# The front of an audio tower in another order of TensorE's work

## The edit

The second weight product moves from behind the centring to a place ahead of it. The centring writes to other banks. The own batch's transposes are done after the centring of batch 6 instead of after that of batch 7, with ScalarE's and VectorE's parts for them moved one batch forward. The values start before the first landmark sums, the keys of the first four batches stand around the second landmark sums and the first convolution behind them; the engines that keep results follow that order. The squares of the positions and the load of `pack_d` change places too. No arithmetic is added or removed.

```diff
--- before.py
+++ after.py
@@ -57,6 +57,8 @@
 ZR = 4
 VLOADS = 8
 XLOADS = (slice(0, 1), slice(1, 2), slice(2, 4), slice(4, 6), slice(6, 8))
+YTAFTER = 6
+DBANK = (2, 3, 6, 7, 0, 1, 2, 3)
 WARMERS = 3
 OUT1 = (3, 7, 4)
 CPL = CHUNKS // VLOADS
@@ -271,8 +273,8 @@
                 sp.dma_start(win[:, b, :], win_in[:, b, :]).then_inc(s[f"ld_x{k}"], 16)
             sp.dma_start(wqkt[:], wqkt_in).then_inc(s["ld_qk"], 16)
             sp.dma_start(pack_b[:], pack_b_in).then_inc(s["ld_b"], 16)
+            sp.dma_start(pack_d[:], pack_d_in).then_inc(s["ld_d"], 16)
             sp.dma_start(pack_c[:], pack_c_in).then_inc(s["ld_c"], 16)
-            sp.dma_start(pack_d[:], pack_d_in).then_inc(s["ld_d"], 16)
             sp.dma_start(rows[:], rows_in.partition_broadcast(P)).then_inc(s["ld_rows"], 16)
             for i in range(TILES):
                 sp.wait_ge(s["fin"], i + 1)
@@ -309,34 +311,31 @@
             pe.wait_ge(s["ld_qk"], 16)
             pe.wait_ge(s["relu"], 2)
             head_products(0, PAIRS, 0)
+            pe.wait_ge(s["relu"], 6)
+            head_products(4, 0, PAIRS)
 
 
             pe.wait_ge(s["ld_b"], 16)
             for b in range(B):
-                k = (b + 2) % 8
                 pe.wait_ge(s["hn_a" if b % 2 and b < 6 else "hn_v"], b // 2 + 1 + (b == 7))
+                if b in (4, 5):
+                    pe.wait_ge(s["g_evac"], b - 3)
                 if b >= 6:
-                    pe.wait_ge(s["g_evac"], b - 5)
+                    pe.wait_ge(s["d_evac"], b - 5)
                 for i in range(TILES):
-                    mm = pe.matmul(bank[k][R, cols(i)], ht[:, b, tile(i)], centre, start=True, stop=True)
+                    mm = pe.matmul(bank[DBANK[b]][R, cols(i)], ht[:, b, tile(i)], centre, start=True, stop=True)
                 mm.then_inc(s["d_mm"], 1)
-
-
-            pe.wait_ge(s["d_evac"], 2)
-            for i in range(TILES):
-                t = pe.transpose(bank[3][R, cols(i)], ht[:, 0, tile(i)], ident)
-            t.then_inc(s["plain_mm"], 1)
-            pe.wait_ge(s["pos_sq"], 2)
-            pe.wait_ge(s["ones_set"], 1)
-            pe.matmul(bank[3][:, TILES * P:], ones[:], possq[:], start=True, stop=True).then_inc(s["p2_mm"], 1)
-            pe.wait_ge(s["yn_done"], 1)
-            for i in range(TILES):
-                t = pe.transpose(bank[2][:, tile(i)], yn[R, i, :], ident[R, R])
-            t.then_inc(s["yt_mm"], 1)
-
-
-
-            pe.wait_ge(s["pads"], 4)
+                if b == YTAFTER:
+                    pe.wait_ge(s["d_evac"], 5)
+                    for i in range(TILES):
+                        t = pe.transpose(bank[0][R, cols(i)], ht[:, 0, tile(i)], ident)
+                    t.then_inc(s["plain_mm"], 1)
+                    pe.wait_ge(s["yn_done"], 1)
+                    for i in range(TILES):
+                        t = pe.transpose(bank[6][:, tile(i)], yn[R, i, :], ident[R, R])
+                    t.then_inc(s["yt_mm"], 1)
+
+
             def landmark_sums(g, k):
                 pe.wait_ge(s["fold_done"], g + 1)
                 for n in range(TWOS * TILES):
@@ -356,17 +355,17 @@
                 pe.wait_ge(s["d_evac"], freed)
                 pe.matmul(bank[k][R, :], y[:, tile(i)], wv, start=True, stop=True).then_inc(s["v_mm"], 1)
 
-            head_products(4, 0, PAIRS)
-            pe.wait_ge(s["d_evac"], 8)
-            landmark_sums(0, 1)
             pe.wait_ge(s["ld_c"], 16)
+            pe.wait_ge(s["pads"], 4)
             pe.wait_ge(s["y_evac"], 1)
-            values(0, 6, 5)
-            landmarks_turned(0, 1)
-            values(1, 7, 6)
-            landmark_sums(1, 2)
-            values(2, 0, 7)
-            landmarks_turned(1, 2)
+            values(0, 1, 6)
+            landmark_sums(0, 7)
+            values(1, 2, 7)
+            landmarks_turned(0, 7)
+            values(2, 6, 3)
+            pe.wait_ge(s["pos_sq"], 2)
+            pe.wait_ge(s["ones_set"], 1)
+            pe.matmul(bank[0][:, TILES * P:], ones[:], possq[:], start=True, stop=True).then_inc(s["p2_mm"], 1)
 
             def convolve(p, k):
                 for i in range(TILES):
@@ -392,25 +391,27 @@
                 mm.then_inc(s["sim2_mm"], 1)
 
 
+            pe.wait_ge(s["lm_done"], 1)
+            pe.wait_ge(s["g_evac"], 4)
+            landmark_keys(0, 0)
+            pe.wait_ge(s["d_evac"], 8)
+            landmark_sums(1, 3)
+            landmark_keys(0, 1)
+            landmarks_turned(1, 3)
             pe.wait_ge(s["v_evac"], TILES)
-            convolve(0, 7)
+            landmark_keys(0, 2)
+            landmark_keys(0, 3)
+            convolve(0, 1)
             pe.wait_ge(s["lm_done"], 2)
-            pe.wait_ge(s["g_evac"], 4)
-            for p in range(PAIRS):
-                if p == 3:
-                    pe.wait_ge(s["conv_evac"], 1)
-                landmark_keys(0, p)
             landmark_keys(1, 0)
             pe.wait_ge(s["a_evac_a"], 2)
             pe.wait_ge(s["a_evac_v"], 2)
-            pe.wait_ge(s["z_evac"], 2)
+            pe.wait_ge(s["conv_evac"], 1)
             for hd in range(HEADS):
                 mm = pe.matmul(bank[1][half(hd), cols(hd // 2, M)], landmarks[:, 0, :], big_a[:, 0, hd, :],
                                start=True, stop=True)
             mm.then_inc(s["own_mm"], 1)
             landmark_scores(0, 2)
-            pe.wait_ge(s["h_sum"], 1)
-            pe.wait_ge(s["p2_done"], 1)
             landmark_scores(1, 3)
             for p in range(1, PAIRS):
                 landmark_keys(1, p)
@@ -424,6 +425,8 @@
             own_keys(range(4))
             pe.wait_ge(s["a_evac_a"], 4)
             pe.wait_ge(s["a_evac_v"], 4)
+            pe.wait_ge(s["h_sum"], 1)
+            pe.wait_ge(s["p2_done"], 1)
             landmark_scores(2, 0)
             pe.wait_ge(s["own_exp"], 1)
             landmark_scores(3, 1)
@@ -733,20 +736,20 @@
 
             for b in range(B):
                 act.wait_ge(s["d_mm"], b + 1)
-                act.activation(d[R, cols(b, TILES), :], bank[(b + 2) % 8][R, 0:TILES * P].rearrange("p (i c) -> p i c", c=P),
+                act.activation(d[R, cols(b, TILES), :], bank[DBANK[b]][R, 0:TILES * P].rearrange("p (i c) -> p i c", c=P),
                                ACT.Copy).then_inc(s["d_evac"], 1)
-                if b == 2:
+                if b == 1:
                     act.wait_ge(s["var"], 1)
                     act.activation(r1_root[R, 0:TILES], var128[R, 0:TILES], ACT.Sqrt, bias=eps[R, 1:2],
                                    scale=(1 + EPS) / P).then_inc(s["own_root"], 1)
                     act.activation(r0[R, :], var128[R, 0:TILES], ACT.Sqrt, bias=eps[R, 0:1], scale=1 / P)\
                         .then_inc(s["own_root"], 1)
-                if b == 5:
+                if b == 6:
                     factor_roots(0)
-            act.wait_ge(s["yt_mm"], 1)
-            act.wait_ge(s["ld_a"], 16)
-            act.activation(y[:, LEAD:LEAD + T], bank[2][:, LEAD:LEAD + T], ACT.Identity, bias=beta, scale=gamma)\
-                .then_inc(s["y_evac"], 1)
+                if b == YTAFTER:
+                    act.wait_ge(s["yt_mm"], 1)
+                    act.activation(y[:, LEAD:LEAD + T], bank[6][:, LEAD:LEAD + T], ACT.Identity, bias=beta, scale=gamma)\
+                        .then_inc(s["y_evac"], 1)
 
             def keep_sums(g, k):
                 act.wait_ge(s["z_mm"], g + 1)
@@ -758,13 +761,12 @@
                 act.activation(vb[R, i, :], bank[k][R, :], ACT.Copy).then_inc(s["v_evac"], 1)
 
             head_products_kept(2)
-            keep_sums(0, 1)
+            keep_values(0, 1)
             factor_roots(1)
+            keep_sums(0, 7)
+            keep_values(1, 2)
             head_products_kept(3)
-            keep_values(0, 6)
-            keep_sums(1, 2)
-            keep_values(1, 7)
-            keep_values(2, 0)
+            keep_values(2, 6)
 
             act.activation(warm[:], eps[:, 0:1], ACT.Exp)
 
@@ -797,11 +799,14 @@
                     act.activation(v_lo[:, cols(c, GRP), :], v_hi[:, cols(c, GRP), :].bitcast(F32), ACT.Copy, scale=-1.0)\
                         .then_inc(s["v_neg_a"], 1)
 
-            convolved(0, 7)
-            negated(0, 4)
             keep_landmark_keys(0, 0)
+            keep_sums(1, 3)
+            negated(0, 1)
             keep_landmark_keys(0, 2)
+            convolved(0, 1)
+            negated(1, 2)
             keep_landmark_keys(1, 0)
+            negated(2, 4)
             act.wait_ge(s["own_max"], 1)
             for p in range(PAIRS):
                 ins = act.activation(x[:, p, :], bank[1][:, cols(p, M)], ACT.Exp, bias=own_mx[:, p:p + 1],
@@ -1070,11 +1075,6 @@
                 dve.tensor_scalar(ht[:, b, LEAD:LEAD + T], ht[:, b, LEAD:LEAD + T], bnmv[:, 0:1], bnr[:, 1:2],
                                   ALU.subtract, ALU.mult).then_inc(s["hn_v"], 1)
 
-            dve.wait_ge(s["ld_d"], 16)
-            dve.tensor_scalar(pos_t2[:], pos_t, -2.0, None, ALU.mult).then_inc(s["pos_sq"], 1)
```

(33 more changed lines are left out.)

## What the kernel has to compute

```python
h = relu(windows @ W.T + b); h = (h - mean(h)) * rsqrt(var(h) + 1e-5)     # over batch and time
x = layernorm(layernorm(h)) * g + b                                        # over channels
q, k, v = split(x @ w_qkv)                                                 # 8 heads of 64
q_l, k_l = landmark_means(q), landmark_means(k)                            # 64 landmarks, 6 tokens each
sim1, sim2, sim3 = q @ k_l.T, q_l @ k_l.T, q_l @ k.T
z = a.T / (max(col_sums) * max(row_sums)); six steps of z = .25*z@(13I - a@z@(15I - a@z@(7I - a@z)))
h = h + (softmax(sim1) @ z @ (softmax(sim3) @ v) + conv33(v)) @ w_out + b_out
u = layernorm(h); w = softmax(scales / (norm(u - positions) + 0.1))
out = h + einsum('btn,btd,nde->bte', w, u, value_weight) @ out_W.T + out_b
```

## Where the time went without the edit

| | |
|---|---|
| median of 3 runs | 179.81 us |
| the 3 runs | 163.88, 180.14, 179.81 us |
| profiled execution, its own time | 163.39 us |
| its span, slowest core (6) | 161.6 us |
| spans of the 8 cores | 159.7 to 161.6 us |
| granted clock, cores 0 to 3 and 5 / 4 / 6 and 7 | 1.000 / 0.998 / 0.989 |
| busy in the span: PE, DVE, ACT, POOL | 94%, 78%, 71%, 46% |
| chain that ended last: PE, DVE, ACT, issue, DMA | 68%, 13%, 6%, 5%, 5% |

### Profiler output for the unedited kernel

How to read it: one execution, slowest core, us unless ns; L and a number is a source line. 1 busy time by engine, 2 the same in 40 slices (tenths; PEclk the granted TensorE clock), 3 DMA queues, 4 the chain that set the end, 5 groups by cost and what they waited for, 6 DMA issues and landing times.

```text
span 161.6 us, 3750 instructions; the slowest of 8 cores (159.7 to 161.6 us)
## 1 busy us (share of the span) xinstructions
PE 151.1 (94%) x1267; PEld 114.5 (71%) x1267; DVE 126.3 (78%) x422; ACT 114.8 (71%) x347; POOL 74.8 (46%) x85
## 2 busy tenths in 40 slices
PE   7895999999979999999999899999998999999993
PEld 3344995675657675879888688888776878877872
DVE  0167896588888968665549899999999987999890
ACT  3257785985687788863275999889887778887750
POOL 4006702019002204027000049999899785699880
PEclk9999699999999999999999999999999999999999
DMA  5899999999999999999960000000000000000000
GB/s 124 186 323 277 279 318 318 337 331 347 286 209 221 211 215 215 211 217 209 160 140 4 0 0 2 2 0 0 6 0 0 0 3 15 0 4 0 2 16 15
DMA packets 4312, 21.02 MB, mean 130 GB/s; under 512 B 466, under 2 KB 1605, under 8 KB 2117
## 3 DMA queue, kind: packets, MB, share of 16 engines
q0 software_dynamic: 2304, 16.78, 41.9%
q1 hardware_dynamic: 1845, 3.94, 9.2%
q10 hardware_dynamic: 144, 0.07, 0.2%
HBM read 20.59 MB, written 0.19 MB: 129 GB/s over the span
## 4 chain that ended last, share of the span: by engine, by line
PE 68%; DVE 13%; ACT 6%; issue 5%; DMA 5%; SPq 1%; ACTq 0%; DVEq 0%
PE bank L652 9%; PE bank L654 9%; PE bank L653 9%; DVE acc L1431 7%; PE bank L435 7%; DMA win<-win_in 5%; PE bank L384 5%; PE bank L321 4%; PE bank L391 2%; PE bank L357 2%; PE bank L439 2%; PE bank L617 2%; PE bank L375 2%; DVE u_tok L1448 2%; PE bank L444 1%
## 5 line engine op out<-in xcount | busy, mean ns | idle before, releaser
L1051 POOL TENSOR_TENSOR acc<-acc,zring 126x512 f32<-126x512 f32 x41 | 52.7, 1293 | 26.6 <-ACT zring L957 24.4
L957 ACT ACTIVATE zring<-bank,fa 126x128 f32<-126x128 f32 x164 | 46.2, 391 | 9.7 <-PE bank L654 8.6
L1431 DVE SCALAR_TENSOR_TENSOR acc<-bank,fa,acc 126x128 f32<-126x128 f32 x172 | 46.3, 341 | 2.1 <-PE bank L654 1.8
L652 PE MATMUL bank<-v_hi,xhi 128*126 128x512 f32 x96 | 38.5, 401 | 0.6 <-DVE acc L1429 0.6
L654 PE MATMUL bank<-v_hi,xlo 128*126 128x512 f32 x96 | 38.1, 397 | 0.0
L653 PE MATMUL bank<-v_lo,xhi 128*126 128x512 f32 x96 | 37.9, 394 | 0.0
L652 PEld LDWEIGHTS bank<-v_hi,xhi 128*126 128x126 f32 x96 | 18.0, 188 | 5.1 <-issue 1.0
L654 PEld LDWEIGHTS bank<-v_hi,xlo 128*126 128x126 f32 x96 | 17.9, 186 | 4.3
L653 PEld LDWEIGHTS bank<-v_lo,xhi 128*126 128x126 f32 x96 | 18.0, 187 | 4.2
L1008 POOL DMA_DIRECT2D v_lo<-vw x8 | 7.1, 1009 | 21.2 <-ACT v_lo L797 21.0
L797 ACT ACTIVATE v_lo<-v_hi 128x512 fp32r<-128x512 f32 x22 | 12.6, 628 | 0.0
(11 more groups left out here) (217 smaller groups left out, 256.0 us busy)
## 6 DMA issues: line engine op xcount, KB each, us to landing
v_hi<-vw POOLq DMA_DIRECT2D x8, 1024.0 KB, 16.5
v_lo<-vw POOLq DMA_DIRECT2D x8, 1024.0 KB, 15.5
pack_c<-pack_c_in SPq DMA_DIRECT2D x1, 1152.0 KB, 12.4
win<-win_in SPq DMA_DIRECT2D x3, 371.0 KB, 7.3
wqkt<-wqkt_in SPq DMA_DIRECT2D x1, 512.0 KB, 9.3
win<-win_in SPq DMA_DIRECT2D x2, 185.5 KB, 3.2
rows<-rows_in SPq DMA_DIRECT2D x1, 192.0 KB, 12.1
pack_b<-pack_b_in SPq DMA_DIRECT2D x1, 190.5 KB, 9.4
```

The source lines that it names most:

```text
L652: pe.matmul(to[R, :], xhi[:, i, :], v_hi[:, cols(c, GRP), :], start=True, stop=False)
L957: ins = act.activation(to, product_bank(i, c)[R, cols(j)], ACT.Copy, scale=fa[R, i, GRP * c + j:GRP * c + j + 1])
L1051: pool.tensor_tensor(to, to, zring[R, n % ZR, :], ALU.add).then_inc(s["accp"], 1)
L1431: ins = dve.scalar_tensor_tensor(to, prod, w, to, ALU.mult, ALU.add)
```

## Forecast, written ahead of the run

The prediction took TensorE as the limit, busy with hardly a gap from 15.53 us. Its terms, 1.1 us saved, 0.36 saved and given back, clock 0 to 1.0, took 163.39 us to 162.3, range 160.8 to 164.5.

## Measured

Run time went up by 9.2%.

| | before | after |
|---|---|---|
| median of 5 executions | 179.24 us | 178.57 us |
| the 5 executions | 163.88, 180.14, 179.81, 163.07, 179.24 | 178.53, 178.57, 179.11, 178.26, 179.74 |
| profiled execution, its own time | 163.39 us | 178.53 us |
| its span, slowest core | 161.6 us | 176.7 us |

The ratio that goes with this is 1.0923, 95% interval 1.0862 to 1.0983. It sets executions of the changed kernel in which two cores of each die ran TensorE at a granted clock of 0.82 beside executions of the kernel before of 163 to 164 us, in which, by their length, none did. Compared with like, the change makes nothing slower, as the experiments show.

A forecast was written before the change was run, and what follows sets the result against it.

The forecast's parts named there:

- taking the profiled 163.39 us as the time to start from: Whole kernel: the forecast subtracts its saving from the profiled run of 163.39 us, which becomes 162.3.
- its way to the slower side: ScalarE's tighter order hands over late, TensorE pauses before the keys, the clock falls there: about 2 us more than saved, 165.2.
- the sum of 162.3: Whole kernel: 1.1 us saved, 0.36 saved and given back, clock 0 to 1.0; 163.39 us becomes 162.3.
- The gap as the place where the time could be saved: After the first weight product TensorE idles 1.75 us for the first normalised batch; the second weight product fills that.
- The size, 1.1 us: Second weight product's 1.16 us, at 23.50 us, leaves the path; overlap with its pipeline neighbours makes that 1.1 us.
- The clock after the gap: Clock 0.61 in the stretch after the gap may not fall with a shorter gap; 0 to 1.0 us saved.
- The last roots, which were to give back most of what the clock brings: First landmark sums, kept behind ScalarE's last roots at 25.91 us, give back 0.36 us and most of the clock's gain.
- The pass-through to the last stage: Behind the reordered part the order is unchanged; the long product stage was to start earlier by the same amount.

## Afterwards

### Why the prediction was wrong

The main cause of the measured 178.57 us is a limit on TensorE's clock to 0.81 of full speed that falls on pairs of cores in some executions, not the new order. In the profiled execution cores 0, 1, 4 and 5 were granted 0.82 of TensorE's speed and took 175.3 to 176.7 us, while cores 2, 3, 6 and 7, with the same program in the same execution at 1.00, took 159.6 to 160.8. I call the former limited. On cores 0 and 1 the clock went from 1.00 to 0.81 between 11 and 12 us, on cores 4 and 5 between 12 and 13, on each ahead of the first instruction that the change moves on TensorE (at 13 us or later). The kernel before falls into the same limit: repeated, 18 of 70 of its executions had a limited pair, against 6 of 25 of the changed one, and three of its first five times must have had one too, by their length (179.2 to 180.1 us). With the three products of zeros at the very start left out, neither kernel had it in 12 executions each. In executions without a limited core the changed kernel took 163.06 us against 163.58, with ratios of 0.9962 (0.9918 to 1.0006) and 0.9967 (0.9932 to 1.0001) in two comparisons: a few tenths of a per cent faster, each by itself not quite clear of no change. Both together are (means of 163.09 us in 19 executions and 163.69 in 52, 0.60 apart with a standard error of 0.15).

**The step that failed: taking the profiled 163.39 us as the time to start from.** The prediction gave a range up to 164.5 us. Two of the three times before stood at 180 us, and it passed them over without a word: the second mode was put at nothing without a reason. It knew one way for the clock to fall (a gap in TensorE's work), and its way to the slower side, 165.2 us, was built on that one alone. What the runs showed in its place is the limit at 0.81, which adds about 16 us to a core and comes in about one execution in four with either kernel. The 163.06 us of executions without it lie inside the range, but that is no credit to the sum of 162.3: half of the forecast 1.1 us was there, and that by another mix than the forecast, as follows.

**The gap as the place where the time could be saved: right.** It said that the second weight product, run in the 1.75 us that TensorE waited for the first normalised batch, would leave the path. It did: the wait on a core at full clock is 0.86 us, and with that product alone put back behind the centring the way from the first weight product to the own batch's landmark product, the first step behind the reordered part, grew from 21.64 to 22.13 us.

**The size, 1.1 us: too large; on a core at full clock 0.5 us for the product's move, and 0.3 us for the whole change (21.95 us before, 21.64 after).** It was read from the slowest core, which had the half-clock stretch and where TensorE was busy without a pause in the centring. At full clock TensorE gets ahead of VectorE and ScalarE. It now waits 0.25 us for the own batch's normalised rows and 0.52 us for `y` (the own batch's normalised tokens, which ScalarE finishes); with the product put back it did not wait for `y`. ScalarE takes the roots of the first four batches ahead of `y` and had itself waited 0.71 us for their squares. The removed waits were 0.31 us for the fold and 0.36 for the values. And the keys, 20 records in one piece that took 4.60 us before (from 29.82 to the own landmark product at 34.42), now stand in four pieces, which take 1.06, 1.14, 1.82 and 1.06 us from start to what follows, 5.08 together. These terms give 1.1 + 0.31 + 0.36 - 0.25 - 0.52 - 0.48 = 0.52 us, where 0.31 was measured; 0.2 us stays without a place. That is read from the traces; no run undid the splitting or the place of the roots alone.

**The clock after the gap: right in kind, and perhaps the larger part of the gain.** It allowed 0 to 1 us if the fall to half speed (1.2 GHz) went away. The fall hits about one core in five: 114 of 518 cores of before that were not limited carry its mark, a mean clock of 0.99 from 3.4 us at 0.50, none of 180 of the changed kernel, and 22 of 86 with the product put back. Such a core takes 161.4 us against 160.4. As the slowest of eight counts, one is enough: executions of before with at least one such core took 163.82 us (43 of them), those without 163.13 (9), nearly the 163.06 of the changed kernel. Nine are few, and in one repeat of the kernel before all ten executions without a limited pair had such a core and took 163.46 us, so how the gain is shared out is not shown. Nor does the gap bring the fall by itself: in the kernel before without the products of zeros, with the same gap, 3 of 96 cores had the mark.

**The last roots, which were to give back most of what the clock brings: wrong place.** The first landmark sums were kept behind those roots, but TensorE waited for neither; what held it was `y`, behind the first roots. **The pass-through to the last stage: open.** On one core of each kernel all 0.31 us arrived (71.68 us before and 71.37 after, from the first weight product to the first long product). Over ten and twenty cores at full clock the medians from the centring to the last stage differ by 0.1 us (68.70 and 68.60), and the stretch behind the reordered part alone varies by 0.7 us from core to core after the change (49.34 to 50.05).

What stays open: why the first five executions of the changed kernel were all limited, with two or three of the four pairs, where 6 of 25 were later. At 28 in 107 five in a row are improbable (about 0.001), but the kernel before stood at three of five there as well, so the conditions may have been different, and five of five against three of five do not part the kernels. Whether the change raises the share under those conditions was not tried. Nor do the runs tell whether it is the zeros themselves or the faster token products behind them (488 ns each in place of 730) that bring the limit.

### What to carry to other kernels

Look at the clock of every core and at every single time before reading a difference: two modes 10% apart in the times of one kernel are larger than anything that a reordering does, and a ratio between them says nothing about the change. Sum a forecast on a core in the state that most cores are in; the slowest one of the profile may be slow for a reason of its own, and here a part of its bottleneck was that reason. A piece of independent work in a gap can pay twice, by its own length and by keeping the clock up (22 of 86 cores with the half-clock stretch when it was taken out of the gap, none of 180 with it there). But where the next engines are just behind TensorE, part of its length goes back as a wait: 1.1 us of work moved brought 0.5.

### What the runs showed of the hardware

- The limit to 0.81 comes to pairs of cores (0 and 1, 2 and 3, ...), not to a die, and either pair of a die can be at 1.00 beside it. In the one trace that has it, it came 11 to 13 us from the start of each of the four cores and held until the last slice, but for a half-clock stretch of 3.4 us on one pair; it costs about 16 us of 160. In one execution a pair had a mean clock of 0.93 and took 165.1 and 166.0 us.
- It costs less time than the clock falls: at 0.81 the centring took 1.20 times as long (5.81 us against 4.86), and a record of the last stage 1.10 times (433 ns against 395).
- Executions of one program differ in it: 28 of 107 with the products of zeros had a limited pair, 79 had none.
- Three products of zeros at the start, meant to have TensorE at full speed for the first data, save 1.3 us on an undisturbed core (160.1 against 161.4 us), and with them goes the risk of 15: the mean over all 25 later executions of the changed kernel is 166.8 us, that of its 12 without them 164.8, which so few do not part (standard error 1.3 us). Over all kernels it is 167.7 us (107) against 164.8 (24), 2.8 apart with a standard error of 0.7.
